# A ring of fifteen groups in place of twelve for the gathered rows of layer 0, with edge keys loaded block by block

### Which function is being tuned?

```python
q = (feature @ Wq.T).reshape(N, H, D)
k = (feature @ Wk.T).reshape(N, H, D)
v = (feature @ Wv.T).reshape(N, H, D)
scores = jnp.einsum('ehd,ehd->eh', q[src], k[dst]) * D ** (-0.5)
mx = jax.ops.segment_max(scores, dst, num_segments=N)
ex = jnp.exp(scores - mx[dst])
den = jax.ops.segment_sum(ex, dst, num_segments=N)
a = ex / den[dst]
msg = v[src] * a[:, :, None]
ft = jax.ops.segment_sum(msg, dst, num_segments=N)
rst = (ft.reshape(N, H * D) @ Wscale.T).reshape(N, H, IN)
return rst.sum(axis=1) + feature
```

### What was edited?

The ring has fifteen groups. Twelve stay in `span`; the other three lie at the start of `rows`, where the keys of all blocks were. The keys now have a ring of two blocks behind them, loaded by SyncE one block at a time, four small loads for each block among the loads of `load_near`. The key rows of the block ends have a semaphore of their own and are loaded ahead of the first block's keys.

```diff
-HOLD = 12
+HOLD = 15
+MAIN = 12
...
-        span = sb("span", [P, SLOTS * 2 * F])
+        span = sb("span", [P, MAIN * PACK * 2 * F])
...
-        slots = span[:].rearrange("p (s f) -> p s f", f=2 * F)
+        ring_main = span[:].rearrange("p (g j f) -> p g j f", g=MAIN, f=2 * F)
+        ring_rest = rows[:, 0:(HOLD - MAIN) * PACK * 2 * F].rearrange("p (g j f) -> p g j f", j=PACK, f=2 * F)
+
+        def held(g):
+
+            g = g % HOLD
+            return ring_main[:, g] if g < MAIN else ring_rest[:, g - MAIN]
...
-        r0 = BLOCKS * (P + 2)
-        keys = rows[:, 0:r0].rearrange("p (b e) -> p b e", b=BLOCKS)
+        r0 = (HOLD - MAIN) * PACK * 2 * F
+        keys = rows[:, r0:r0 + 2 * (P + 2)].rearrange("p (b e) -> p b e", b=2)
+        r0 += 2 * (P + 2)
...
-            v.wait_ge(s_keys, 16 * (HEADS + 2))
+            v.wait_ge(s_ends, 16 * 2)
...
-                v.tensor_tensor(prod, slots[:, s:s + PACK, 0:F],
+                v.tensor_tensor(prod, held(g)[:, :, 0:F],
...
-                link(v.tensor_tensor(pen[:], keys[:, b, 1:P + 2], keys[:, b, 0:P + 1], ALU.not_equal))
+                v.wait_ge(s_keys[b % 2], 16 * HEADS * (b // 2 + 1))
+                v.tensor_tensor(pen[:], keys[:, b % 2, 1:P + 2], keys[:, b % 2, 0:P + 1], ALU.not_equal).then_inc(att["pen"], 1)
+                v.wait_ge(att["pen"], b + 1)
...
-                                slots[:, s:s + PACK, F:2 * F].rearrange("p j (h d) -> p j h d", h=HEADS),
+                                held(g)[:, :, F:2 * F].rearrange("p j (h d) -> p j h d", h=HEADS),
...
-                    g.indirect_dma_start(slots[:, s % SLOTS, :], None, qv_d[:, :],
+                    g.indirect_dma_start(held(b)[:, s % PACK, :], None, qv_d[:, :],
...
-            for h in range(HEADS):
-                sp.dma_start(keys[h * SPAN:(h + 1) * SPAN], bass.AP(key_d.tensor, 0, [[P, SPAN], [SPAN * P, BLOCKS], [1, P + 2]])).then_inc(s_keys, 16)
+
+            def load_keys(b):
+
+                at_least(sp, att["pen"], b - 1)
+                for h in range(HEADS):
+                    sp.dma_start(keys[h * SPAN:(h + 1) * SPAN, b % 2, :],
+                                 bass.AP(key_d.tensor, b * SPAN * P, [[P, SPAN], [1, P + 2]])).then_inc(s_keys[b % 2], 16)
+
             for i, row_key in enumerate((last_key, first_key)):
-                sp.dma_start(row_key, bass.AP(key_d.tensor, i, [[0, 1], [P, SCORES + 1]]), allow_slow_non_contiguous=True).then_inc(s_keys, 16)
+                sp.dma_start(row_key, bass.AP(key_d.tensor, i, [[0, 1], [P, SCORES + 1]]), allow_slow_non_contiguous=True).then_inc(s_ends, 16)
+            load_keys(0)
             for g in range(HROWS, PACKS):
                 load_near(g)
+                if g % BPACKS == HROWS and g // BPACKS + 1 < BLOCKS:
+                    load_keys(g // BPACKS + 1)
```

More of the change, by code:

```diff
@@ L324, in graph_layers @@
         s_key = sem("s_key")
-        s_keys = sem("s_keys")
+        s_keys = sems("s_keys", 2)
+        s_ends = sem("s_ends")
         s_h1 = sem("s_h1")
@@ L342, in graph_layers @@
                    weighed=sem("att_weighed"), distance=sem("att_distance"), hot=sem("att_hot"), wcol=sem("att_wcol"),
-                   summed=sem("att_summed"), added=sem("att_added"), stayed=sem("att_stayed"))
+                   summed=sem("att_summed"), added=sem("att_added"), stayed=sem("att_stayed"), pen=sem("att_pen"))
         def gsems(name):
@@ L542, in times @@
             def times(g):
-                s = g * PACK % SLOTS
                 v.wait_ge(att["rows"][g % 4], 16 * PACK * (g // 4 + 1))
@@ L620, in weigh @@
             def weigh(g):
-                b, t, s = g // BPACKS, g % BPACKS * PACK, g * PACK % SLOTS
+                b, t = g // BPACKS, g % BPACKS * PACK
                 v.wait_ge(att["weights"], b + 1)
```

### What does the profiler show before the change?

The page is one execution under the profiler, slowest core; times in us unless marked ns, Lnnn a source line. Parts: engine busy times, 40 slices in busy tenths (PEclk is TensorE's granted clock), DMA queues, the critical chain, the costliest instruction groups (busy, mean ns, idle before and its releaser), DMA issues.

```text
span 4784.2 us, 85351 instructions
## 1 busy us (share of the span) xinstructions
PE 3012.7 (63%) x9778; PEld 2124.1 (44%) x9778; DVE 2376.6 (50%) x7854; ACT 1674.8 (35%) x6707; POOL 3167.5 (66%) x3352
## 2 busy tenths in 40 slices
PE   5466666666663666666668666666666766666665
PEld 4455555555552434343444334434444434434444
DVE  5466666666665344443447444444445444444444
ACT  3233434344442333333337333333332433333332
POOL 3666666666644777777762577777774477777775
PEclk9566556666655555555559655555556755555555
DMA  4533333334313222222213211111112411111112
GB/s 141 126 109 106 111 105 110 109 108 111 108 55 62 53 53 53 53 53 53 53 38 158 97 52 53 52 52 53 52 52 84 177 52 53 52 53 52 53 52 67
DMA packets 197669, 369.32 MB, mean 77 GB/s; under 512 B 61841, under 2 KB 117849, under 8 KB 197546
## 3 DMA queue, kind: packets, MB, share of 16 engines
q0 software_dynamic: 115776, 265.60, 20.2%
q1 hardware_dynamic: 81770, 102.36, 6.8%
HBM read 301.24 MB, written 66.49 MB: 77 GB/s over the span
## 4 chain that ended last, share of the span: by engine, by line
PE 31%; DMA 27%; issue 15%; DVE 14%; POOL 7%; DVEq 4%; POOLq 1%; ACT 0%; SPq 0%; ACTq 0%
PE ps L1300 24%; DMA span<-t_d,idx 21%; POOL span L889 6%; DMA span<-qv_d,idx 6%; DVE SUMS L668 5%; PE ps L1326 2%; PE ps L1327 2%; DVE SUMS L618 2%; DVE work L625 1%; DVEq L390 1%; DVEq L668 1%; PE ps L1241 1%; DVE work L548 1%; DVE onehot L495 1%; PE ps L1265 1%
## 5 line engine op out<-in xcount | busy, mean ns | idle before, releaser
L877 POOL DMA_INDIRECT span<-t_d,idx x2352 | 2227.5, 947 | 867.6 <-PE ps L1300 584.4
L1300 PE MATMUL ps<-span,onehot 128*128 128x128 f32 (+1 forms) x4704 | 1854.5, 497 | 1154.3 <-DVE SUMS L668 656.7
L1300 PEld LDWEIGHTS ps<-span,onehot 128*128 128x128 f32 x4704 | 1179.9, 312 | 1830.1 <-DVE SUMS L668 1066.8
L983 ACT ACTIVATE rows<-span 128x128 f32 (+1 forms) x2352 | 729.9, 310 | 2040.6 <-DMA span<-t_d,idx 2040.5
L668 DVE TENSOR_TENSOR SUMS<-SUMS,ps 128x128 f32 (+1 forms) x2352 | 679.6, 289 | 1404.4 <-PE ps L1300 1395.4
L889 POOL DMA_INDIRECT span<-qv_d,idx x832 | 810.0, 974 | 452.9 <-issue 225.7
L495 DVE TENSOR_SCALAR onehot<-iota_row,col 128x128 f32<-128x128 f32 x2352 | 724.1, 308 | 335.7 <-PE ps L1300 333.1
L1199 PE MATMUL ps<-big,work 128*128 x1664 | 381.0, 400 | 377.1 <-DVE work L539 376.6
L1199 PEld LDWEIGHTS ps<-big,work 128*128 128x128 f32 x1664 | 325.7, 291 | 435.6 <-issue 435.5
L992 ACT ACTIVATE onehot<-iota_row,near 128x128 f32<-128x128 f32 x832 | 304.9, 396 | 447.0 <-PE ps L1241 432.3
L967 ACT ACTIVATE idx<-col 128x1 int32 (+1 forms) x2352 | 437.1, 187 | 0.1
(11 more groups left out here) (196 smaller groups left out, 1531.7 us busy)
## 6 DMA issues: line engine op xcount, KB each, us to landing
t_d<-rows SPq DMA_DIRECT2D x98, 512.0 KB, 2.6
span<-t_d,idx POOLq DMA_INDIRECT x2352, 2.5
work<-near_d SPq DMA_DIRECT2D x208, 128.0 KB, 3.1
span<-qv_d,idx POOLq DMA_INDIRECT x832, 2.8
qv_d<-rows SPq DMA_DIRECT2D x49, 128.0 KB, 1.7
t_d<-rows SPq DMA_DIRECT2D x3, 838.5 KB, 12.8
rows<-key_d SPq DMA_DIRECT2D x4, 422.5 KB
out<-X SPq DMA_DIRECT2D x1, 1600.0 KB
```

The source lines that it names most:

```text
L877: g.indirect_dma_start(ring[:, k, 0:width], None, table, bass.IndirectOffsetOnAxis(ap=idx[:, k:k + 1], axis=0)).then_inc(q["rows"][k], 16)
L983: a.activation(where[:, bass.ds(at, 1), 0:width], ring[:, k, 0:width].rearrange("p (a f) -> p a f", a=1), ACT.Copy).then_inc(done, 1)
L1300: t.matmul(ps[k][:, 0:width], onehot[:, k, :], ring[:, k, 0:width], start=True, stop=True).then_inc(g["summed"], 1)
```

### How fast was the old version?

| what | value |
|---|---|
| time, median of 3 runs | 4802.99 us (4798.82 to 4807.02) |
| the profiled execution's own time | 4785.97 us |
| its span in the trace | 4784.2 us |
| mean granted clock of TensorE, share of full | 0.574 |
| first and last gather of layer 0 start at | 117.3 us and 1374.7 us |
| busy in the span: TensorE, VectorE, ScalarE, GpSimd | 3012.7, 2376.6, 1674.8, 3167.5 us |

### What did the forecast say?

The prediction took GpSimd's own pace to bound the gathers: 832 x 1.276 = 1062 us in place of 1258 us, 196 us less at most. It took 190 us off and predicted 4613 us, range 4598 to 4655.

### What happened to the run time?

The kernel now needs 4.0% less time.

The changed kernel took 4611.56 us (median of 4 runs, 4606.1 to 4613.83) beside 4804.09 us for the kernel before (4798.82 to 4807.02). The ratio is 0.9599, with a 95% interval of 0.9582 to 0.9615, so 192.5 us are gone.

What follows compares the result with a forecast made beforehand.

Steps and rivals of the forecast that it cites:

- this loop: GpSimd waits 222.7 us for VectorE's weighing to free groups, VectorE 392.6 us for gathered rows; five slots between end this.
- Who sets the pace then: In the gather stage, GpSimd's own pace remains; VectorE needs 4.2 us a slot against 5.1 us for four gathers.
- The sum: Gathers of 1258 us shrink to 1062 us, 196 us less at most; a cross-check by waits leaves 185 us.
- GpSimd's pace: Each of 832 gathers takes 974 ns busy plus 0.30 us gap, 1062 us in all.
- the earlier end keys: At the start, the end keys' earlier arrival is hidden behind the gathers and gains nothing.
- The slack: At each block's end, the two longer slots fit into the three groups of slack.
- The way to slower: Key loads delay local rows 3.1 us in 26 blocks, 81 us, and latencies eat the gain: 4884 us; slower had 0.02.

### Why was the prediction right?

**The main cause.** The kernel became 4% faster because GpSimd no longer waits for VectorE to free a ring group. With twelve groups and a lag of ten slots, a group was needed again two slots after the weighing freed it, and the gathers waited 222.7 us for the weighing, in 127 waits; with fifteen they wait 13.1 us, all of it the usual 0.30 us gap. With the ring of fifteen kept and the weighing put three slots later, so that again two slots lay between, the kernel took 4798.2 us beside 4790.1 us for the kernel before on the same chip, and 218.5 us of waits were back. With a ring of twelve and only the key loads changed it took 4774.7 us, so these did not make the gain. The prediction named this loop, and it held.

**Who sets the pace then.** The prediction said GpSimd, by its own issue of gathers, and not VectorE. The gathers after the change follow each other with 0.30 us between them from the first to the last, VectorE still waited 202.8 us for rows, and a ring of fourteen groups took 4600.3 us where fifteen took 4600.4 us on the same chip: more distance brings nothing, because nobody makes GpSimd wait.

**The sum.** It put the gathers at 1062 us, "196 us at most" less, and took 190 us off. In the traces the stage of gathers went from 1258.4 to 1077.0 us, 181.4 us less. The idle time between gathers fell by 195.1 us, close to the 196 us of the sum. The term that was off is GpSimd's pace: 832 x 1.276 us came from a mean gather of 974 ns, and the mean after is 990 ns (823.7 us of busy time for 832), which is 13.7 us more. That the measured 4611.6 us lies so near to the forecast of 4613 us is partly luck. In the two profiled executions only 175.8 us are gone, since the first gather also started 4.1 us later, which no one had foreseen; but the profiled execution of before was some 18 us faster than the median that the forecast was counted from. On a second chip, where the experiments ran, the medians lie 188.1 us apart (4788.5 and 4600.4 us).

**The keys.** The prediction gave the earlier end keys no worth, as hidden behind the gathers. For the ring of fifteen this is what was measured: with only the end keys held back, so that VectorE started 10.3 us later, the kernel took 4602.1 us, the changed kernel beside it 4600.4 us. It is so because of the ring, however. With twelve groups and only the key loads changed, the kernel took 4774.7 us against 4790.1 us, 15.4 us less. In the kernel before, the late first weighing makes the thirteenth group's gather wait 11.84 us; with the new key loads this wait is 1.14 us, and the stage of gathers is 8.6 us shorter in the traces. The rest of the 15.4 us is not accounted for.

**The slack.** The prediction counted on three groups of slack for the two long slots at a block's end. One was nearly enough: with thirteen groups the kernel took 4611.1 us, where fifteen took 4600.4 us on the same chip.

**The way to slower.** Key loads that hold up the local rows behind them did not show: no wait of VectorE for those rows is among its waits in layer 0, although SyncE issues 104 small key loads between them, and the local rows' median from issue to landing is 3.1 us before and after. Nor did other latencies keep a slot at its length: it fell from 1258.4 / 208 = 6.05 us to 1077.0 / 208 = 5.18 us.

### What carries over to other kernels?

In a ring between a producer and a consumer that frees groups with a lag, count the slots between the freeing and the next use, not the groups: here two were too few by under a microsecond a slot (6.05 us against 5.18 us), three nearly enough, four as good as five. When both engines show waits for each other, add up the loop (free, refill, land, consume) and compare it, for each slot of distance, with the pace of either engine alone; the gain ends where one engine's own pace is reached. A delay at the start that costs most of its length in a tight ring may cost nothing once the ring has slack, so the parts of such a change are not to be added up.

### What did the runs show of the hardware?

The gather itself became slower as the stage became denser. Its mean was 974 ns before, 972 ns in a ring of twelve with only the key loads changed and 970 ns in a ring of fifteen with the weighing three slots later, the three kernels in which GpSimd often waits; without waits it was 990 ns in the changed kernel (988 ns on the second chip) and 986 ns with the end keys held back. The median is 946 to 949 ns in all of them, so the longer gathers, up to 1518 ns, make the difference: 101 of 832 took over 1000 ns before, 177 after. VectorE's busy share in the steady stretch rises along with it, as the busy times in a window of 900 us show (DVE busy is the third figure after the length). Before:

```profile
200.00:1100.00 900.00, 568.09 (x2546) 507.17 (x2546) 557.13 (x1529) 355.20 (x960) 576.80 (x593) 0.63 0.39 109
```

After:

```profile
200.00:1100.00 900.00, 598.65 (x2989) 526.48 (x2988) 662.13 (x1805) 397.56 (x1127) 688.44 (x695) 0.70 0.48 129
```

VectorE is busy for 557 us before and 662 us after; the share of the DMA engines, the last figure but one, rises from 0.39 to 0.48. The long gathers go together with one instruction of VectorE, the addition of a product from PSUM into `SUMS` (line 618 before, 629 after). Of the gathers that overlap such an addition in time, 99 of 473 took over 1000 ns before and 169 of 567 after; of the others, 2 of 359 before and 8 of 265 after. Where a weighing, with both inputs in SBUF, overlaps as well, it is 67 of 196 before and 119 of 265 after. The Trainium skill, page "GPSIMD Engine Reference", section "Key points", says that GpSimd shares its SBUF interfaces with VectorE and that the two contend where a VectorE instruction runs in a 2-port mode or has two inputs in SBUF. The overlap fits such sharing, though the addition takes one of its inputs from PSUM. No run here changes VectorE's load alone, and the DMA engines are busier as well, so the cause stays open.

TensorE's mean granted clock, the figure before the share of the DMA engines, is 0.63 of full speed before and 0.70 after, a mean over stretches at 1.2 and at 2.4 GHz. In the window above it is 0.70 to 0.73 in all kernels with three slots and more between freeing and next use, and 0.63 to 0.64 in those with two. No run changes the clock alone; the gathers, which set the pace after the change, do not wait for TensorE.

From issue to landing a gather of 128 rows of 1 KB took 2.9 us in the median. The Trainium skill, page "DMA: Bandwidth & Descriptors", section "Anatomy of one DMA", gives about 2.0 us plus the bytes at 436 GB/s for a DMA issued from GpSimd, by which 131 KB would take an estimated 2.3 us; the trace shows more, and the measurement decides. What limits the stage now is neither this time nor the bandwidth: all transfers together move 129 GB/s in the window above, at 0.48 of the DMA engines' time. It is the issue of the gathers: GpSimd is busy with each for 0.94 us at least, with 0.30 us between two.
